# Message-phase scores in two column tiles of 64 rows

**Profiler page.** One profiled execution on the slowest core, in us unless ns is written; L12 is line 12 of the kernel. 1 busy time (PEld: TensorE's weight loads), 2 busy tenths in 40 slices (PEclk: granted clock), 3 DMA queues, 4 the chain that ended last, 5 costly groups with the idle time before them and its releaser, 6 DMA issues. The chain is left out here.

```text
span 3243.6 us, 77984 instructions
## 1 busy us (share of the span) xinstructions
PE 3104.1 (96%) x25664; PEld 2875.5 (89%) x25664; DVE 2413.2 (74%) x5042; ACT 1648.3 (51%) x5686; POOL 1069.2 (33%) x1103
## 2 busy tenths in 40 slices
PE   7999999987999999999979999999999969999998
PEld 6999999976999999999968999999999968999997
DVE  5888888865787777787765666767666657878776
ACT  5777787773233333233323333333333328888887
POOL 3333333322444443444431222122222223444442
PEclk9999999998999999999989999999999989999999
DMA  3111111102101111101111111111111111111110
GB/s 121 41 45 39 45 40 45 40 30 90 39 30 37 39 37 39 39 30 37 39 52 42 49 49 49 49 49 44 37 48 49 41 49 42 50 53 54 51 52 32
DMA packets 145229, 149.19 MB, mean 46 GB/s; under 512 B 9744, under 2 KB 142736, under 8 KB 145168
## 3 DMA queue, kind: packets, MB, share of 16 engines
q1 hardware_dynamic: 145168, 148.42, 14.8%
HBM read 98.05 MB, written 50.33 MB: 46 GB/s over the span
## 5 line engine op out<-in xcount | busy, mean ns | idle before, releaser
L773 ACT ACTIVATE l_probs<-l_s,l_s_shift 128x128 f32<-128x128 f32 x1536 | 593.9, 397 | 8.0 <-DVE l_s_shift L922 7.9
L780 ACT ACTIVATE l_probsT<-l_back 128x512 f32<-128x512 f32 x384 | 217.0, 599 | 173.6 <-PE l_back L617 173.6
L773 ACT ACTIVATION_READ_ACCUMULATOR l_probs<-l_s,l_s_shift 128x1 f32 x1536 | 301.6, 196 | 0.0
L913 DVE TENSOR_TENSOR l_s<-l_SO,l_bias 128x1536 f32<-128x1536 f32 x128 | 224.7, 1756 | 52.1 <-PE l_SO L608 39.7
L1678 POOL TENSOR_SCALAR l_second_t<-l_second_t 128x768 f32<-128x768 f32 x62 | 172.5, 2783 | 240.8 <-DVE l_second_t L1628 240.8
L918 DVE TENSOR_REDUCE l_s_max<-l_s 128x12 f32<-128x1536 f32 x128 | 223.1, 1743 | 2.3
L617 PE MATMUL l_back<-ident,l_probs 128*128 128x128 f32 x1536 | 214.2, 276 | 6.4 <-ACT l_probsT L780 3.9
L617 PEld LDWEIGHTS l_back<-ident,l_probs 128*128 128x128 f32 x1536 | 180.7, 142 | 15.4 <-issue 6.8
L111 PE MATMUL l_front<-l_hT_hi,l_wq_hi 128*128 128x256 f32 x576 | 177.1, 307 | 3.6 <-DVE l_hT_lo L892 3.6
L1663 POOL TENSOR_SCALAR_AFFINE_SELECT l_first_w<-l_first_adjT 128x256 f32<-128x256 f32 x32 | 14.6, 457 | 495.1 <-DMA l_first_adjT<-in_adjT 495.1
L111 PE MATMUL l_front<-l_hT_hi,l_wk_hi 128*128 128x256 f32 x576 | 170.5, 296 | 0.0
(11 more groups left out here) (280 smaller groups left out, 10930.1 us busy)
## 6 DMA issues: line engine op xcount, KB each, us to landing
x_mid<-x SPq DMA_DIRECT2D x96, 384.0 KB, 2.5
x<-x_mid SPq DMA_DIRECT2D x96, 384.0 KB, 3.3
x<-in_x SPq DMA_DIRECT2D x32, 384.0 KB, 3.2
out<-x SPq DMA_DIRECT2D x32, 384.0 KB, 2.5
l_adj<-in_adj SPq DMA_DIRECT2D x64, 128.0 KB, 2.9
l_first_adj<-in_adj SPq DMA_DIRECT2D x64, 128.0 KB, 2.4
l_second_adj<-in_adj SPq DMA_DIRECT2D x64, 128.0 KB, 2.1
l_first_adjT<-in_adjT SPq DMA_DIRECT2D x32, 128.0 KB, 2.5
```

The costliest lines, as they stand in the source:

```text
L773: ins = nc.scalar.activation(probs[:, g, r, c, :], s[:, g, r, c, :], ACT.Exp, bias=s_shift[:, g, r, c:c + 1], accum_out=s_sum[:, g, c, r:r ...
L780: nc.scalar.activation(probsT[:, g, c].rearrange("p r k -> p (r k)"), back[slot][:, :], ACT.Copy).then_inc(back_free[slot].sem, 1)
L913: nc.vector.tensor_tensor(s[:, g], S, b[:, None, None, :].to_broadcast([P, R, C, P]), ALU.add).then_inc(s_taken.sem, 1)
```

**Starting point.**

| what | value |
|---|---|
| time, median of 3 runs | 3242.25 us (3239.48 to 3245.93) |
| profiled execution: its time / its span | 3245.34 us / 3243.6 us |
| TensorE (PE) busy | 3104.1 us, 96% |
| TensorE weight loads (PEld) busy | 2875.5 us, 89% |
| VectorE (DVE) busy | 2413.2 us, 74% |
| ScalarE (ACT) busy | 1648.3 us, 51% |
| GpSimd (POOL) busy | 1069.2 us, 33% |
| mean granted TensorE clock | 0.983 |

**Reference program.**

```python
adj_tri = jnp.triu(adj, k=1)
diag_mask = jnp.triu(adj, k=0) - adj_tri
h = hidden_state
for l in range(L):
    m_left = jnp.einsum('bsh,oh->bso', h, W_left[l])
    m_right = jnp.einsum('bsh,oh->bso', h, W_right[l])
    u_left = jnp.einsum('bih,bjh->bij', h, m_left) / temper
    u_right = jnp.einsum('bih,bjh->bij', h, m_right) / temper
    u = u_left * adj_tri + u_left * diag_mask + u_right * jnp.swapaxes(adj_tri, 1, 2)
    delta_exp_u = jnp.exp(u) * adj
    attention = delta_exp_u / (jnp.sum(delta_exp_u, axis=2, keepdims=True) + 1e-10)
    h_lin = jnp.einsum('bsh,oh->bso', h, W_lin[l]) + b_lin[l]
    ctx = jnp.matmul(attention, h_lin)
    h = jax.nn.relu(_layer_norm(ctx, ln_a[l], ln_b[l]))
```

**Modification.**

`pe_scores` exchanges its operands: the 64 columns of `hT` at a time are now the stationary side, and `mT` moves. The products of rows 0 to 63 and of rows 64 to 127 of `U` go to two column tiles of TensorE, and each takes 192 of the 256 columns of both sides, those that its triangles use. The two sides lie next to each other in `mT`, the right one first. The 64 x 64 blocks of `U` that nothing writes are cleared once at the start of the phase, so that the multiply with `w` still reads all of it. The left and right weights are stored untransposed, and GpSimd writes the two triangles of `w` in the other order. The wait for the copies of h in front of the scores is gone; they wait for the clearing.

```diff
--- before.py
+++ after.py
@@ -1175,6 +1175,7 @@
 
 class Stage:
 
+    SCORE_TILE = 64
 
     def __init__(self, nc, core, ctx, kind, index, weights, biases, norm):
         self.nc, self.core, self.kind, self.index, self.norm = nc, core, kind, index, norm
@@ -1214,7 +1215,7 @@
             self.junk = sb("junk", [P, G, P])
         else:
             self.adjT = sb("adjT", [P, 2, G, P])
-            self.mT = sb("mT", [P, 2, C, T])
+            self.mT = sb("mT", [P, C, G, 2, P])
             self.lin = sb("lin", [P, G, D + 1])
             self.w = sb("w", [P, 2, G, 2, P])
             self.uw = sb("uw", [P, G, 2, P])
@@ -1244,6 +1245,7 @@
             self.self_ready = sig("self_ready", G)
         else:
             self.w_ready = sig("w_ready", 2)
+            self.u_cleared = core.signals.once(f"{tag}_u_cleared", 1)
         self.ctx_full = sig("ctx_full", G)
         self.ctx_free = sig("ctx_free", G)
         self.var_ready = sig("var_ready", G)
@@ -1381,18 +1383,24 @@
 
     def pe_scores(self, pe, k):
 
-        nc = self.nc
-
-        self.h_copied(pe, k)
+
+
+
+        nc = self.nc
+
+        pe.wait_ge(self.u_cleared.sem, self.u_cleared.base + 1)
         for n in (4, 5):
             pe.wait_ge(self.free[n % 2].sem, at(self.free[n % 2], k, n // 2 + 1))
         pe.wait_ge(self.shift_ready.sem, at(self.shift_ready, k, 0))
         for g in range(G):
             t = slice(g * P, (g + 1) * P)
-            for side in range(2):
-                out = self.U[:, (2 * g + side) * P:(2 * g + side + 1) * P]
-                for c in range(C):
-                    ins = nc.tensor.matmul(out, self.mT[:, side, c, t], self.hT_f[:, c, t],
+            for c in range(C):
+                sides = self.mT[:, c, g].rearrange("p s i -> p (s i)")
+                for first in range(0, P, self.SCORE_TILE):
+                    rows = slice(first, first + self.SCORE_TILE)
+                    needed = slice(first, first + P + self.SCORE_TILE)
+                    ins = nc.tensor.matmul(self.U[rows, 2 * g * P:2 * (g + 1) * P][:, needed],
+                                           self.hT_f[:, c, t][:, rows], sides[:, needed],
                                            start=c == 0, stop=c == C - 1)
         ins.then_inc(self.u_full.sem, 1)
 
@@ -1449,8 +1457,8 @@
         nc, n = self.nc, 2 + 2 * side + half
         chunks = ((0, 1), (2,))[half]
         act.wait_ge(self.full[n % 2].sem, at(self.full[n % 2], k, n // 2 + 1))
-        nc.scalar.activation(self.mT[:, side, chunks[0]:chunks[-1] + 1, :],
-                             self.ring[n % 2][:, 0:len(chunks) * T].rearrange("p (c t) -> p c t", t=T),
+        nc.scalar.activation(self.mT[:, chunks[0]:chunks[-1] + 1, :, 1 - side, :],
+                             self.ring[n % 2][:, 0:len(chunks) * T].rearrange("p (c g t) -> p c g t", g=G, t=P),
                              ACT.Copy).then_inc(self.free[n % 2].sem, 1)
 
     def act_exp_u(self, act, k):
@@ -1660,10 +1668,10 @@
 
         pool.wait_ge(self.uw_done.sem, at(self.uw_done, k - 1, 0))
         pool.sem_inc(self.core.unwatched.sem, 1)
-        nc.gpsimd.affine_select(out=self.w[:, parity, :, 0, :], in_=self.adjT[:, parity], compare_op=ALU.is_ge, fill=0.0,
+        nc.gpsimd.affine_select(out=self.w[:, parity, :, 1, :], in_=self.adjT[:, parity], compare_op=ALU.is_ge, fill=0.0,
                                 base=0, pattern=[[0, G], [-1, P]], channel_multiplier=1
                                 ).then_inc(self.w_ready.sem, 1)
-        nc.gpsimd.affine_select(out=self.w[:, parity, :, 1, :], in_=self.adj[:, parity], compare_op=ALU.is_gt, fill=0.0,
+        nc.gpsimd.affine_select(out=self.w[:, parity, :, 0, :], in_=self.adj[:, parity], compare_op=ALU.is_gt, fill=0.0,
                                 base=0, pattern=[[0, G], [1, P]], channel_multiplier=-1
                                 ).then_inc(self.w_ready.sem, 1)
 
@@ -1945,6 +1953,7 @@
             if kind == 2:
                 for S in (A, B):
                     nc.vector.memset(S.lin[:, :, D:D + 1], 1.0)
+                    nc.vector.memset(S.U[:, :], 0.0).then_inc(S.u_cleared.sem, 1)
             norm.dve_moments(dve, 0, 0)
             norm.dve_xhat(dve, 0)
             core.weights.dve_low(dve, 0, 2)
@@ -2174,8 +2183,9 @@
         for s in "lsr":
             out[f"l1_w{s}{j}"] = chunks(a[f"L1_gnn_W{s}"][j].T)
             out[f"l1_b{s}{j}"] = a[f"L1_gnn_b{s}"][j]
-        for name, key in (("left", "W_left"), ("right", "W_right"), ("lin", "W_lin")):
-            out[f"l2_{name}{j}"] = chunks(a[f"L2_gnn_{key}"][j].T)
+        for name, key in (("left", "W_left"), ("right", "W_right")):
+            out[f"l2_{name}{j}"] = chunks(a[f"L2_gnn_{key}"][j])
+        out[f"l2_lin{j}"] = chunks(a["L2_gnn_W_lin"][j].T)
         out[f"l2_b{j}"] = a["L2_gnn_b_lin"][j]
     for layer, g, b in ((1, "L1_gnn_ln_w", "L1_gnn_ln_b"), (2, "L2_gnn_ln_a", "L2_gnn_ln_b")):
         out[f"l{layer}_gammaT"], out[f"l{layer}_betaT"] = column(a[g][0]), column(a[b][0])
```

**Estimate beforehand.** TensorE was taken to bound the message phase; each of 64 score blocks was to fall from 2.59 to 2.1 us, saving 32 us. Forecast 3209 us, range 3194 to 3234, chances 0.87 faster, 0.04 same, 0.09 slower.

**Effect.** Change in run time: -1.1%.

| | before | after |
|---|---|---|
| time, median of 4 runs each | 3244.09 us (3239.48 to 3246.46) | 3209.7 us (3207.56 to 3210.07) |
| ratio, 95% interval | | 0.9894 (0.9877 to 0.9911) |
| TensorE busy | 3104.1 us, 96% | 3066.7 us, 96% |
| TensorE weight loads busy | 2875.5 us, 89% | 2801.4 us, 87% |
| VectorE busy | 2413.2 us, 74% | 2435.5 us, 76% |

What follows compares the result with a forecast made beforehand.

Steps and rivals of the forecast that it cites:

- What bounds it: Message phase: TensorE, busy 872.39 of 880 us with no recorded wait for scores, bounds it; score-block savings shorten time nearly one for one.
- Whether the tiles overlap: Score blocks: two column tiles of 64 should overlap, as the attention phase's four tiles of 32 run side by side.
- The size of a block: Score block: 12 x 162 ns plus about 0.15 us, 2.1 us instead of 2.59; 32 us saved over 64 blocks.
- the edge inside the block: Score block: about 0.15 us to fill and drain, taken from attention blocks' 0.79 us against 0.65.
- The fear of neighbours: Inside a score block: pairs of instructions on the same tile stand next to each other, so some gain may be lost.
- The strongest way to slower: Score blocks: tiles do not overlap or are blocked, 3.89 us a block, 83 us more, 3325 us; chance of slower 0.09.
- The order behind the scores: VectorE's 0.69 us multiply by the weights keeps its shape and starts earlier; the order behind it keeps its distances.

**Why the prediction was right.**

**The main cause.** The change makes the kernel 34 us faster (3244.09 to 3209.7 us, ratio 0.9894, 0.9877 to 0.9911), and all but some 5 us of this is so because TensorE, which bounds the message phase, streams 192 columns per score instruction on two column tiles at the same time, in place of 256 columns' worth on the whole array. The 5 us stayed when the scores went back to the whole array and the other edits were kept; what gives them is open (see the gain left out, below). Both halves are needed, and each was taken away alone. With both sets of products on one tile, so that 24 instructions of the same size could not overlap, the kernel took 3336.94 us, and a block 4.04 us instead of 2.10. With the two tiles overlapping but all 256 columns taken, it took 3251.88 us, more than before the change. The tiles by themselves win nothing: each holds half of the stationary columns, and two at once do the work of one whole array. What they buy is that each half of the rows may stop at its own columns. With four tiles of 32 rows and 160 columns each, the step went on as it should: 1.77 us a block and 3192.21 us.

**What bounds it.** The prediction read TensorE busy 872 of 880 us and no wait of it at the scores, and concluded that what the score blocks save is saved by the kernel. TensorE's recorded waits in these 880 us before the change are four, none of them at the scores (us in total, times, longest):

```profile
PE l_second_ring L111 <- DVE l_second_hT_lo L1481: 5.1, 1, 5.1
PE l_second_ctx L1407 <- DVE l_second_c L1591: 1.2, 1, 1.2
PE l_second_ring L1309 <- DVE l_first_t L1619: 1.1, 1, 1.1
PE l_second_ctx L1407 <- issue: 0.2, 1, 0.2
```

The conclusion held. One pair of graphs took 28.35 us before and 27.33 after; times 32 pairs that is 33 us.

**Whether the tiles overlap.** The prediction took this from the attention phase, where 24 instructions on four tiles of 32 take 0.79 us. It held for two tiles of 64 as well: in the trace of the changed kernel two instructions start 7 ns apart, and a next such two every 162 ns. The Trainium skill, TensorEngine Tiling (Array Packing), Key Properties, says that different tiles can load weights and multiply in parallel; by that rule, the trace agrees, with those 7 ns.

**The size of a block.** Foretold were 12 x 162 ns plus 0.15 us to fill and drain, 2.1 us; measured were 2.10 us in both stages. The 162 ns came out by luck: they were scaled from 108 ns, which is the block's 2.59 us over 24, while inside the block one instruction starts every 112 ns, and 1.5 times that is 168. Most of the difference is a part of each instruction's time that does not grow with its columns: two of 128 columns take 8 ns more than one of 256. The saving was counted against 2.59 us for all blocks, but the second stage's blocks took 2.67 us. The blocks therefore gave 0.49 + 0.57 = 1.06 us a pair, 34 us in all, where 32 were foretold.

**A cost left out.** The prediction counted the edge inside the block only. The work ahead waits too: the context product in front of the second stage's scores took 0.74 us to their start instead of 0.65, the one behind 0.75 instead of 0.65, and the last message products ahead of the first stage's scores 0.10 us longer. That is 0.29 us a pair, 9 us in all. It belongs to the column tiles and not to the exchange or to the overlap: with everything on one of the two tiles it is the same 0.74 and 0.75 us, and with the operands exchanged on the whole array it is 0.64 and 0.65. In the trace, the weight loads of a tiled block start together with its first product, where before they started 0.11 us ahead of it in the first stage and 0.32 us in the second. The Trainium skill, TensorEngine Tiling (Array Packing), Key Properties, says that a change of the tiling mode, as opposed to the tile, drains TensorE. The trace agrees with such a drain, with the 0.1 us on each side.

**A gain left out.** About 0.2 us a pair came back outside the scores: the messages behind the first stage's scores took 3.19 instead of 3.26 us, and the stretch from the second stage's context to the messages behind it about 0.14 us less. A kernel with the scores back on the whole array, in instructions of 128 columns and blocks of the old length, but with the operands exchanged and the wait for h dropped, kept some 5 us of the gain (3237.42 us, ratio 0.9983, 0.9973 to 0.9992). So this part does not come from the tiles. Which of the remaining edits gives it (the dropped wait, the exchange, the other layout of the messages) stays open. That the forecast total of 3209 us came out within 1 us is luck: the cost of 9 us and the gain of some 7 us that it left out nearly cancel.

**The fear of neighbours.** The prediction named as a risk that the two instructions of one f32 product stand next to each other on one tile and block the other tile. This was no cost. In the changed kernel the two products that start 7 ns apart at the head of a block both take 377 ns, as only the first on a tile does (the others take 326), so the second tile's first does not wait for the first tile's second. Even with six instructions of a tile in a row, then six of the other, a block took 2.48 us instead of 2.10, and the kernel 3234.7 us; with all of them on one tile it was 4.04. The expectation written ahead of that run, 3280 us or more, was wrong: instructions do not wait in order for a tile that is busy. The strongest way to slower in the prediction, no overlap at all, was put at 3325 us, and when overlap was taken away 3336.94 us were measured: such a block took 4.04 us where the prediction had 3.89.

**The order behind the scores.** In the prediction VectorE was to start earlier and keep its distances. It did start earlier, but the sum of the two sides, right behind the multiply, grew in the first stage from a median of 1165 ns to 1728 ns, while the same sum in the second stage stayed at 425. Most of VectorE's 22 us of added busy time is this: 32 x (1.71 - 1.17) = 17 us. It cost next to nothing: in the whole message phase TensorE has one recorded wait for what follows from this sum, 2.1 us, where before it had one of 1.7. What the sum met is shown with what the runs showed of the hardware, at the end.

**What to carry to other kernels.**

Where a matmul's result is used only in a triangle, exchange the operands so that the rows of the result lie on column tiles, let each tile stream only the columns that its rows need, and count the columns that one tile streams: 256 on the whole array, 192 on two tiles and 160 on four took 2.6, 2.1 and 1.8 us a block here. Add some 0.1 us on each side of every block for the switch to tiles and back, and keep such blocks long. Look then at what the engine behind meets when it starts earlier, even if it has slack now.

**What the runs showed that was not expected.**

**An earlier start met GpSimd.** VectorE's sum of two f32 operands and GpSimd's sum into x, around one block of the first stage. Before the change:

```profile
2026.94 1.84 POOL L1683 TENSOR_TENSOR x<-x,l_second_t 128x768 f32 x1 [0.26 <-POOL l_second_t L1678]
2027.91 1.17 DVE L1556 TENSOR_TENSOR l_first_u<-l_first_uw 128x256 f32<-128x256 f32 x1
```

and after it:

```profile
2014.15 1.84 POOL L1691 TENSOR_TENSOR x<-x,l_second_t 128x768 f32 x1 [0.26 <-POOL l_second_t L1686]
2014.56 1.71 DVE L1564 TENSOR_TENSOR l_first_u<-l_first_uw 128x256 f32<-128x256 f32 x1
```

In both, VectorE's sum ends 0.3 us after GpSimd's (2029.08 against 2028.78, and 2016.27 against 2015.99), whenever it began. So it is in all 29 blocks of either kernel where the two meet, 279 to 289 ns. VectorE's multiply by the weights, just ahead of the sum, takes its usual 0.69 us beside the same GpSimd instruction; it reads one of its operands from PSUM, the sum reads both from SBUF. The view of the sum alone, over the whole kernel after, with minimum, median and maximum in ns:

```profile
L1564 DVE TENSOR_TENSOR l_first_u<-l_first_uw x32: 424/1728/2028, 1713.5 to 2561.2; 128x256 f32<-128x256 f32 x32
L1564 DVE TENSOR_TENSOR l_second_u<-l_second_uw x32: 424/425/426, 1748.9 to 2595.8; 128x256 f32<-128x256 f32 x32
```

The second stage's sum meets nothing and takes 425 ns. With both products on one tile, where the block took 4.04 us and the sum came later, the first stage's took 425 ns as well:

```profile
L1564 DVE TENSOR_TENSOR l_first_u<-l_first_uw x32: 424/425/427, 1714.4 to 2682.3; 128x256 f32<-128x256 f32 x32
```

So the 0.5 us that TensorE won ahead of this sum were spent waiting in it. Which of the two waits is decided by who starts first. With four tiles of 32, VectorE's sum began 57 to 75 ns ahead of GpSimd's in every other block. There it took 425 ns, and GpSimd's took 2.08 us instead of 1.84:

```profile
2032.98 0.42 DVE L1564 TENSOR_TENSOR l_first_u<-l_first_uw 128x256 f32<-128x256 f32 x1
2033.04 2.08 POOL L1691 TENSOR_TENSOR x<-x,l_second_t 128x768 f32 x1 [0.26 <-POOL l_second_t L1686]
```

The Trainium skill, SBUF — State Buffer, Terms, calls the ports that VectorE and GpSimd share an exclusive lock for the full instruction, under which the loser fully blocks; by that rule, the trace agrees, with the sum's end held to GpSimd's end.

**Tiles do not keep to the program's order of starts.** With the instructions ordered six and six, the fourth start of a block was 6 ns behind the third and had the longer duration of a tile's first instruction (377 ns against 326), so it was the other tile's, started ahead of instructions that the program has before it. The Trainium skill, TensorE: Matmul & The Clock Gate, Part 3, says that matmuls start and end in strict order of the program. The measurement differs for two column tiles, as the last of 24 starts came at 2.22 us where that order would need about 3.2, and the measurement decides.

**Each short instruction has a price of its own.** On the whole array at the full granted clock, f32 instructions of 128 columns started every 112 ns and those of 256 columns every 216 ns: 8 ns less for the same columns, 0.09 us a block of 24 against 12.
